# A decoder layer on eight cores: cross attention and feed-forward with fp32 turns, other PSUM banks and a pipeline of eight rounds

## What was changed

The first stage stays. In the second:

- **Turns.** `x1`, `xq` and `hq` are turned in fp32, by plain fp32 matmuls with the identity (`turn_whole`). ACT copies the turned tile to fp16 (high part), PE adds minus that high part onto the same PSUM bank (`take_off`), and ACT copies what is left (low part). ACT's fp16 copies and POOL's subtractions ahead of the turns go.
- **h as one row.** The quantisation of h takes all 704 elements with each instruction; the scaling instruction that was separate from the division's denominator goes, for h and for x.
- **Order.** 16 + 7 rounds in place of 16 + 4 steps. In round r: attention output of tile r, x1 turned of r-1, queries of r-2, scores of r-3, context and second norm of r-4, gate and up of r-5, hq turned of r-6, down of r-7, output of r-8. Each engine has a written list of its own.
- **PSUM banks.** The scores of one pair of head groups now sit in banks 2 and 3, those of the other in 6 and 7; `first_scores`, the products and the shift are issued for one pair at a time. Queries and two more buffers are doubled.
- **Keys and values** of tiles 8 to 15 are spread over rounds 0 to 6.
- **`stay_warm`** is gone.

```diff
+            def turn_whole(to, src, n):
+                for c in range(n):
+                    ins = pe.matmul(to[:, c * P:(c + 1) * P], src[:, c * P:(c + 1) * P], ident, start=(c % 4 == 0), stop=True,
+                                    skip_group_check=True)
+                return ins
+            def take_off(to, neg, high, width):
+                for first in range(0, width, 512):
+                    n = min(512, width - first)
+                    ins = pe.matmul(to[:, first:first + n], neg, high[:, first:first + n], start=False, stop=True,
+                                    skip_group_check=True)
+                return ins
...
+            def tile_products(t, pair):
...
+                    for idx in range(PER_BANK):
+                        for n, (q_part, k_part) in enumerate(PARTS):
+                            for g in (2 * pair, 2 * pair + 1):
...
+            for r in range(TILES + 7):
+                turn_attention(r)
...
+                rest_of_hq(r - 7)
...
+                down(r - 7, (0, 1))
+                first_scores(r - 3, 1)
+                rest_of_x1(r - 2)
+                turn_xq(r - 5)
...
+                turn_context(r - 4)
+                rest_of_queries(r - 3)
+                first_scores(r - 3, 0)
+                down(r - 7, (2,))
+                rest_of_xq(r - 5)
+                project_context(r - 4)
...
+                gate(r - 5, 0)
+                turn_tile_maxima(r - 3)
+                tile_products(r - 3, 1)
+                up(r - 5, 0)
+                tile_products(r - 3, 0)
+                shift_scores(r - 3, 0)
...
+                gate(r - 5, 1)
+                shift_scores(r - 3, 1)
+                project_attention(r)
+                up(r - 5, 1)
...
+                attend_tile(r - 3, 0)
...
+                attend_tile(r - 3, 1)
+                turn_hq(r - 6)
+                project_queries(r - 2)
+                turn_x1(r - 1)
+                turn_attended(r - 3)
...
-                if cx is None and dn is not None:
-                    pe.wait_ge(s["q_low_b"], TILES)
-                    stay_warm(ident16[:, :], wgu[:, 0, 0, 0:4 * P], 26 if ga is not None else 22)
```

First scores wait for the low part of x1 two tiles ahead:

```diff
+            def first_scores(t, pair):
...
+                    if pair:
+                        at_least(pe, "h_low", t - 3)
+                    else:
+                        at_least(pe, "h1", t - 2)
+                        pe.wait_ge(s["x1_low"], min(t + 2, TILES))
```

POOL, and the last part of DVE's list:

```diff
-                if dn is not None and ga is not None:
-                    low_of_h(0, dn)
-                    low_of_h(1, dn)
...
+            def take_off_constants(t):
+                if tile(t):
+                    pool.wait_ge(s["rounded"], t + 1)
+                    link(pool.tensor_tensor(tg[:, :], tg[:, :], hm[:, :], ALU.subtract))
+            def scale_h(t):
+                if tile(t):
+                    at_least(pool, "ht_ps", t)
+                    pool.tensor_tensor(blocks(hq[:, 0:I]), blocks(tg[:, :]), spread(hs[:, t % 2, :]), ALU.mult)\
+                        .then_inc(s["hq"], 1)
...
+                invert(c)
+                dequantise_x(ga)
+                normalise_tile_context(c)
+                if tile(hd):
+                    at_least(dve, "hq", hd)
+                    round_h.divide(hh[:, hd % 2, :])
+                tile_maxima(r - 2, 1)
+                tile_maxima(r - 2, 0)
```

More of the change, by code:

```diff
@@ L39 @@
 XT_LOAD = 4
[L41 to L44, removed]
+MEM_TILES = {"last maxima": range(0, 1), "exponentials": range(1, 2), "context": range(2, 3), "attention": range(3, 8)}
 PIECES = 12
@@ L253, in at_least, with tile, at_bank @@
                 eng.wait_ge(s[name], count)
[L256 to L264, removed]
+        def tile(t):
+            return 0 <= t < TILES
+        def at_bank(n):
+            return scores[:, n, :] if n < GROUPS else bank[n - GROUPS]
         def fill_target(part, f):
@@ new lines, in rest_of_hq, with down @@
+            def rest_of_hq(t):
+                if tile(t):
+                    pe.wait_ge(s["h_high"], t + 1)
+                    take_off(work[:, 2:4, :].rearrange("p b n -> p (b n)"), neg_ident[:, 2, :], hqt16[:, 0, :], IP)\
+                        .then_inc(s["ht_rest"], 1)
+            def down(t, parts):
+                if tile(t):
+                    for n in parts:
+                        h_part, w_part = PARTS[n]
+                        if n == 0:
+                            at_least(pe, "sum_f", t)
+                            if t == 0:
+                                pe.wait_ge(s["k_low"], TILES)
+                        pe.wait_ge(s[("h_high", "h_low")[h_part]], t + 1)
+                        for c in range(IC):
+                            ins = pe.matmul(at_bank(1)[:, 0:D], hqt16[:, h_part, c * P:(c + 1) * P], wdn[:, w_part, c, :],
+                                            start=(n == 0 and c == 0), stop=(n == len(PARTS) - 1 and c == IC - 1))
+                    if n == len(PARTS) - 1:
+                        ins.then_inc(s["down_c"], 1)
@@ new lines, in normalise_x1, with part_of_x1 @@
+            def normalise_x1(t):
+                if tile(t):
+                    act.wait_ge(s["shift_o"], t + 1)
+                    act.activation(x1[:, t % 4, :], no.r[:, t % 2, :], ACT.Identity, bias=no.shift[:, 0:1],
+                                   scale=no.rstd[:, 0:1]).then_inc(s["x1"], 1)
+            def part_of_x1(t, part):
+                if tile(t):
+                    act.wait_ge(s[("xt_ps_b", "xt_rest_b")[part]], t + 1)
+                    act.activation(flat(xt16_b[:, part, :, :]), at_bank(3)[:, 0:D], ACT.Copy)\
+                       .then_inc(s[("x1_high", "x1_low")[part]], 1)
@@ new lines, in gate_tanh, with part_of_hq @@
+            def gate_tanh(t, half):
+                if tile(t):
+                    act.wait_ge(s["gate" + str(half)], t + 1)
+                    act.activation(th[:, half, :], at_bank((4, 0)[half])[:, 0:HALF], ACT.Tanh,
+                                   scale=0.5 / (F_SCALE * NUDGE)).then_inc(s["tanh" + str(half)], 1)
+            def part_of_hq(t, part):
+                if tile(t):
+                    act.wait_ge(s[("ht_ps", "ht_rest")[part]], t + 1)
+                    act.activation(hqt16[:, part, :], work[:, 2:4, :].rearrange("p b n -> p (b n)")[:, 0:IP], ACT.Copy,
+                                   scale=1.0 / H_SCALE).then_inc(s[("h_high", "h_low")[part]], 1)
@@ L1133, in divide @@
                 def divide(self, src):
                     ready(self.done)
-                    self.done = mark(dve.tensor_tensor(blocks(self.norm), blocks(src), spread(self.nudged), ALU.mult))
+                    self.done = mark(dve.tensor_tensor(blocks(self.norm), blocks(src), spread(self.inverse), ALU.mult))
                 def exponents(self):
```

915 lines of the change are left out of this document (457 added, 458 removed).

## The program it belongs to

```
x = LN(x + self_attention(x))                      # 16 heads of 16, a time bias
x = LN(x + cross_attention(x, ctx))                # keys and values from ctx, 16 heads of 16
x = LN(x + ffn(x))

def ffn(x):                                        # all weights also quantised
    g, u = fp4(x) @ fp4(w_gate).T, fp4(x) @ fp4(w_up).T     # 256 -> 704
    return fp4(silu(g) * u) @ fp4(w_down).T                 # 704 -> 256

def fp4(x):            # along the last dimension, in blocks of 16
    scale = max(max|block| / 6, 1e-12)
    return nearest of {0, .5, 1, 1.5, 2, 3, 4, 6}(|x| / scale) * sign(x) * scale
```

## The kernel as it stood

| | |
|---|---|
| median of 3 runs | 467.56 us (467.47 to 467.68) |
| profiled execution, slowest core (2) | 467.95 us, of which the span from its first to its last instruction is 466.4 us |
| spans of the eight cores | 462.9 to 466.4 us |
| PE (TensorE matmul) busy | 398.8 us, 86% of the span |
| DVE busy | 374.0 us, 80% |
| ACT busy | 311.4 us, 67% |
| POOL busy | 187.7 us, 40% |
| mean granted TensorE clock | 0.965 of full speed |

### Profiler output for the unedited kernel

How to read it: one execution, slowest core, us unless ns; L and a number is a source line. 1 busy time by engine, 2 the same in 40 slices (tenths; PEclk the granted TensorE clock), 3 DMA queues, 4 the chain that set the end, 5 groups by cost and what they waited for, 6 DMA issues and landing times.

```text
span 466.4 us, 14260 instructions; the slowest of 8 cores (462.9 to 466.4 us)
## 1 busy us (share of the span) xinstructions
PE 398.8 (86%) x5892; PEld 286.6 (61%) x5892; DVE 374.0 (80%) x988; ACT 311.4 (67%) x595; POOL 187.7 (40%) x319
## 2 busy tenths in 40 slices
PE   1699999998999977879889988988988898898883
PEld 1466767676767855647657666765766676565542
DVE  3689999999673334488999999999999999988890
ACT  2278879788977673555776776777677677765232
POOL 2024242424012431126546645754664565465421
PEclk9789999999999998799999999999999999998997
DMA  8941111111462100000011011101101100000000
GB/s 186 308 167 20 20 18 20 20 21 13 49 175 27 52 24 22 3 25 23 4 35 35 2 35 36 35 4 35 35 1 36 35 13 1 15 12 1 13 12 24
DMA packets 42305, 18.82 MB, mean 40 GB/s; under 512 B 34048, under 2 KB 40192, under 8 KB 42112
## 3 DMA queue, kind: packets, MB, share of 16 engines
q1 hardware_dynamic: 42240, 17.90, 15.8%
HBM read 13.70 MB, written 4.19 MB: 38 GB/s over the span
## 4 chain that ended last, share of the span: by engine, by line
PE 42%; DVE 37%; ACT 10%; DMA 4%; issue 4%; POOL 1%; SPq 0%; DVEq 0%; POOLq 0%; ACTq 0%
PE work L98 21%; PE scores L98 15%; DVE mx L122 13%; PE work L101 5%; ACT e L104 3%; DMA wself<-w_self 3%; DVE q L119 3%; PE scores L101 2%; DMA wraw<-ctxt 2%; DVE wnorm L116 2%; ACT scores L104 2%; DVE r_n L116 1%; DVE st_n L128 1%; DVE wmagic L113 1%; DVE tg L116 1%
## 5 line engine op out<-in xcount | busy, mean ns | idle before, releaser
L122 DVE TENSOR_REDUCE mx<-scores 128x8 bf16<-128x1024 f32 x64 | 76.1, 1214 | 0.9 <-PE scores L98 0.9
L98 PE MATMUL scores<-wgu,xqt 128*128 128x352 f16 x384 | 63.3, 316 | 0.9 <-ACT xqt L104 0.9
L104 ACT ACTIVATE e<-scores 128x1024 f32<-128x1024 f32 x64 | 62.4, 1036 | 2.1 <-PE scores L98 1.7
L98 PEld LDWEIGHTS scores<-wgu,xqt 128*128 128x128 f16 x384 | 37.7, 99 | 20.7 <-ACT xqt L104 1.6
L104 ACT ACTIVATE q<-work,qk_scale 128x256 f16<-128x256 f32 x96 | 40.2, 473 | 11.8 <-PE work L98 11.8
L104 ACT ACTIVATE scores<-bias_kq 128x1024 f32<-128x1024 f32 x32 | 32.8, 1024 | 16.4 <-DVE mx L122 16.3
L98 PE MATMUL work<-wdn,hqt 128*128 128x256 f16 x288 | 38.0, 281 | 6.1 <-ACT hqt L104 6.1
L98 PE MATMUL work<-e,v 128*32 128x128 f32 x1024 | 40.0, 288 | 1.4 <-ACT e L104 1.4
L116 POOL TENSOR_TENSOR wnorm<-wnorm,wmagic 128x384 f32<-128x384 f32 x12 | 11.0, 915 | 65.9 <-DVE wnorm L116 65.9
L104 ACT ACTIVATE hqt<-work 128x768 f16<-128x768 f16 x32 | 24.2, 807 | 19.7 <-PE work L101 19.7
L98 PEld LDWEIGHTS work<-wdn,hqt 128*128 128x128 f16 x288 | 26.5, 100 | 13.5 <-ACT hqt L104 8.9
(11 more groups left out here) (156 smaller groups left out, 1031.7 us busy)
## 6 DMA issues: line engine op xcount, KB each, us to landing
wraw<-w_ffn SPq DMA_DIRECT2D x3, 768.0 KB, 15.7
xt_a<-xt SPq DMA_DIRECT2D x4, 512.0 KB, 15.8
x_o<-x SPq DMA_DIRECT2D x16, 128.0 KB, 2.2
ctx_dram<-ctx SPq DMA_DIRECT2D x16, 128.0 KB, 3.2
wraw<-ctxt SPq DMA_DIRECT2D x4, 512.0 KB, 8.6
att<-ctx_dram SPq DMA_DIRECT2D x16, 128.0 KB, 2.1
out<-y_sb SPq DMA_DIRECT2D x16, 128.0 KB, 1.7
wself<-w_self SPq DMA_DIRECT2D x2, 512.0 KB, 9.3
```

The lines of the kernel that those rows point to most:

```text
L98: return self.carry(self.engine.matmul(*a, **k))
L104: return self.carry(self.engine.activation(*a, **k))
L122: return self.carry(self.engine.tensor_reduce(*a, **k))
```

## On the chip

The kernel now needs 1.6% less time.

The changed kernel takes 460.22 us, median of 4 runs (459.12 to 460.66). The ratio to the kernel before, both run on the same chip, is 0.984, 95% interval 0.982 to 0.987. The profiled execution took 459.12 us, of which the span is 457.4.

The account below looks back on a forecast made before the run. It took the middle before as a loop between engines, none full, with PE filled by the change. Start +3.2, filling -8.5, full rounds +2.9, two rounds after -2.3, drain +0.9 rounded the time to 461 us; range 451 to 472.

Parts of the forecast that it names:

- the filling: From first scores of tile 0 to those of tile 4: 55.9 us in place of 67.6, put at -8.5.
- the drain: From first scores of tile 15 to the end: 52.4 us against 51.5, so +0.9.
- the start: Up to the first scores of tile 0: 170.5 us in place of 167.3, +3.2 for added work ahead.
- near 226: Sign of being right: first scores of tile 4 come near 226 us.
- near 407: Sign of being right: first scores of tile 15 come near 407 us.
- PE, +2.5 us a tile: Work added on PE by fp32 turns, products and shift by pairs; full round 16.7 us against 16.38.
- rival 3: PE has room, added work hides and DVE's 14.3 sets the round: time 430; chance 0.03.
- rival 2: Fp32 weight loads on PE are not hidden: +2.2 us a tile, time 496, or 487; chance 0.04.
- waits that only such thin rounds have: Allowance of 2.5 us added to the sum for the light first rounds, between first scores of tiles 0 and 4.
- rival 4: Gaps on PE go and the ends are dense: round 16.2, no thin-round waits, time 452; chance 0.15.
- The clock's term: At the end, without stay_warm, two losses from the clock falling to 1.2 GHz: 3.0 us added.
- Rival 1: ACT's low part of x1 comes late for first scores: 17.3 a round, time 470; chance 0.20.

Follow-up runs that it names:

- e11: The changed kernel with all 48 products in one block, unread matmuls in the drain (10 and 26) and the shift as one block of four: 437.79 us, ratio 0.937.
- e2: The changed kernel with the fp32 turn of xq done twice on PE: 465.50 us, ratio 0.998.
- e12: e11 with 16 unread matmuls in place of 26 ahead of the turn of hq of tile 15: 435.55 us, no ratio.
- e5: The changed kernel with 10 and 26 unread matmuls put where PE would stand for hq of tiles 13 and 15: 456.16 us, ratio 0.977.
- e9: The kernel before with its stay_warm matmuls taken out and nothing else changed: 467.58 us, ratio 1.001.
- e4: The changed kernel with one more ACT copy, into a spare buffer, ahead of the high part of x1: 459.16 us, ratio 0.983.
- e7: The changed kernel with all 48 products in one block and hq split before twelve fp16 turns: 446.03 us, ratio 0.956.

## Afterwards

### Why the prediction came out as it did

The forecast was 461; the time is 460.22. The sign and the size hold, but not by every step: the filling was off by 4.4 and the drain by 3.5, in opposite directions, and the start by 2.1. That the sum comes so near is in part luck. The forecast's span was 459.4 where the table has 457.4, and the table is of the fastest of the four executions. Of the signs that the prediction named, the round, the waits of PE and the turn of hq came as said; the first scores of tile 4 came at 220.0 and those of tile 15 at 401.5, 6 us ahead of "near 226" and "near 407".

- **PE, +2.5 us a tile: held.** By the rows of one round: hq 1.44 + 0.32 against 0.77, +0.99 (forecast +0.88); x1 0.62 and xq 0.55 with their rests against 0.26 each, +0.65 (+0.6); products 1.45 against 0.78, +0.67 (+0.8); shift 0.64 against 0.39, +0.25 (+0.2; the 0.39 is a whole length, and e11 has 0.32 from start to start). Sum +2.56. On 14.6 busy in a step before, this is 17.2, and the round is 16.79: 0.4 went with the waits, where 0.5 had been forecast. e2 shows that such a sum is worth its face: 0.44 came back as 0.45.
- **Busy share of weight loads: it misleads here.** PEld is busy 76% of the middle while PE has no gap, so the 24% are not free. By the rule of the Trainium skill (Perfetto Trace Analysis, Identifying the Most-Contended Engine) PE would have a quarter of each round to spare; e2's +0.45 speaks against it in this kernel. That was rival 3, and it fell, as did rival 2: twelve fp32 records of 128 columns take 1.44, with loads of 0.19 each beside them.
- **The start, +3.2: measured +1.1.** This too was mis-sized. From 150 us to the first scores PE is busy 16.8 us where it was 15.3, so the work ahead of them grew by 1.6 and not by 3.2, and its gaps fell from 2.1 to 1.6. The first pair of tile 0 is no later at all (167.34 against 167.31).
- **The filling, 55.9: measured 51.5. This is the step that missed.** The four rounds take 10.6, 10.4, 14.4 and 16.1 us; the sum of their PE work had been put at 12.1, 10.4, 13.1 and 15.8, together 51.4. To this I had added 1.8 for a wait for maxima and 2.5 for "waits that only such thin rounds have". They are not there: PE is busy 51.23 of these 51.53 us. (The prediction's own terms come to 53.2 before the 2.5, not 53.4.) This half of rival 4 came true; its other half, a round of 16.2, did not.
- **The drain, +0.9: measured +4.3. The clock's term was sized too small**, 3.0 for two losses. The order of work was forecast at 49.4 without it. In e12, where the clock holds, up of tile 15 ends where `hq` starts, at 415.6; the hidden row takes 8.3 (8.2 forecast), turn to end of down 5.0 (4.5), the end 5.2 (5.2). The stretch before that is 31.8 in e5 (31.5). Sum 50.3, so the clock cost 5.6 of the 55.9, near the 5.7 above: the turn of hq and its rest run slow too, and tile 13's down as well as tile 15's.
- **`stay_warm`.** The drain term rested on its being worth something in the kernel before. e9 says it was worth nothing there (1.001, 1.000 to 1.002). The half clock of the changed drain is real, but the removal of `stay_warm` is not what made the difference between the two kernels: the old drain costs the same with and without it. In the changed kernel, where PE stands longer for `hq`, such matmuls are worth something, as e5 shows.
- **Rival 1** (ACT on PE's path) fell with the changed kernel's own trace: the low part of x1 is ready 0.39 us before it is wanted, and PE waits for nothing in the middle. e4 adds that 0.38 more on ACT is free.
- **DVE 14.3, ACT 10.4, POOL 6.3**: 14.6, 10.3 and 6.5 were measured. DVE's 14.6 holds 1.2 us that I had not foreseen: the last section tells where from.

### What to carry to other kernels

Find out first whether the bounding engine is full or stands in a loop. Here what was added to PE came back whole in the one (0.44 as 0.45) and by half in the other (0.46 as 0.24), and the change turned the second kind into the first. Once an engine is full, count what it issues, kind by kind from start to start, and then look for work that can go side by side: matmuls in different groups of rows were worth more than anything else tried (16.79 to 15.49 a round). And a cost of the ends is worth as much as one of the middle: the gain of this change is nearly all in the filling of its pipeline, and dummy matmuls that keep the clock up must end when the work arrives that PE waits for: ten too many cost 2.2 us.

### What the runs showed of the hardware

- **Row groups.** 24 products in two groups of 32 rows take 0.68 us, and 48 in four groups take 0.68. A passage from full-array matmuls to such a block costs 0.1 (six matmuls of gate take 1.00 ahead of one and 0.90 ahead of a full-array group), and the way back as much: 24 products take 0.77 when a full-array group follows.
- **DVE beside POOL.** The norm of x2 on DVE took 405 ns before and 1597 after. Timeline of the changed kernel, DVE and POOL:

```profile
308.88 1.52 POOL L114 TENSOR_TENSOR tg<-tg,hm 128x704 f32<-128x704 f32 x1
308.95 1.60 DVE L111 TENSOR_SCALAR x<-r_n,mv_n,rstd_n 128x256 f32<-128x256 f32 x1
```

  DVE's instruction starts 0.07 us behind POOL's and ends 0.15 behind it: it waits for all of it. The Trainium skill (SBUF — State Buffer, SBUF: two separate sides) says that the two share a port pair as an exclusive lock, when the DVE instruction runs in a mode with two ports or has two inputs in SBUF against a GpSimd instruction that reads SBUF, and that the one that comes second is blocked for the whole of the other's instruction; the trace agrees on the blocking, and does not show the mode. Here it cost nothing, since PE was full; in e7 it set the round.
- **The clock.** In the changed kernel the granted clock is 1.00 from 156 to 374 us, where PE never stands longer than 1.1 us. In the drain it falls to 1.2 GHz behind the waits of 2.26 and 3.66 us (0.56 of full speed from 424 to 428 us, 0.50 from 445 to 449), and e5 has 0.99 for the stretch from 374 us to the end, where the change has 0.91.
